# A two-layer transformer kernel: stacked rows of the second layer spread over zeroed 128-row tiles, and the first batch's maxima in ten units

## What was changed

The stacked rows of part-set `u` go to partitions `u, u+5, ..., u+115` in place of 24 adjacent ones, and the three shift rows to partitions 3, 8 and 13. Both tiles are first zeroed whole by two DMAs, and the matmuls read all 128 partitions. The sixteen units of maxima become ten, of which four hold a 128-column and a 384-column block side by side, four one 512-column block, and two a 256-column block of two groups; the ring of two bank sets starts at the second unit. Matmuls whose results nothing reads are put at other places. The DMA of the ones rows moves ahead of the stacks.

```diff
-DATA = PARTS * PARTS * DH
-ROWS = DATA + PARTS
-FILL_FIRST = {0: 6, 1: 3}
-ORDER = (0, 2, 1, 3)
+STEP = 5
+SHIFT_ROWS = slice(PARTS, PARTS + STEP * PARTS, STEP)
+MAX_UNITS = (((0, 0, 0), (0, 2, P)), ((0, 3, 0),), ((1, 0, 0), (1, 2, P)), ((1, 3, 0),), ((0, 1, 0), (1, 1, 2 * P)),
+             ((2, 0, 0), (2, 2, P)), ((2, 3, 0),), ((3, 0, 0), (3, 2, P)), ((3, 3, 0),), ((2, 1, 0), (3, 1, 2 * P)))
+UNIT_ENDS = (2, 3, 5, 6, 8, 10, 11, 13, 14, 16)
-SINGLE = 5
+FILL_NORM = 6
+FILL_PROJ = 3
...
         def unit_bank(u):
-            return 4 if u >= SINGLE and u % 2 else 0
+            return 4 if u >= 2 and u % 2 == 0 else 0
...
+            sp.wait_ge(a_pv, 2 * B * H)
+            for t in (q_st, k_st):
+                sp.dma_start(t[:].rearrange("p (h n) -> p h n", n=N),
+                             zeros[:].unsqueeze(1).to_broadcast([P, B * H, N])).then_inc(s_zero, 16)
+            sp.wait_ge(k_ones, 1)
+            sp.wait_ge(s_zero, 32)
+            sp.dma_start(k_st[SHIFT_ROWS, :].rearrange("t (h n) -> t h n", n=N),
+                         ones_k[:].unsqueeze(1).to_broadcast([PARTS, B * H, N])).then_inc(s_ones, 16)
+
+            def stack_rows(u):
+                return slice(u, u + STEP * (PARTS * DH - 1) + 1, STEP)
...
                 for u in range(PARTS):
-                    at = PARTS * u * DH
-                    sp.dma_start(q_st[at:at + PARTS * DH, b * H * N:(b + 1) * H * N],
+                    sp.dma_start(q_st[stack_rows(u), b * H * N:(b + 1) * H * N],
...
+            def unread(n, bank):
+                for _ in range(n):
+                    mm(ps[:, bank, :], vi[:, 0:P], vi[:, feat(0)], start=True, stop=True)
+
             def max_unit(u):
 
-                g, q = u // NB, ORDER[u % NB]
-                n = (q + 1) * P
-                if u % NB == 0:
-                    pe.wait_ge(s_k1, g + 1)
                 if u == 0:
                     pe.wait_ge(s_raw, 2)
                     pe.wait_ge(s_v, 1)
-                elif u <= SINGLE - 1:
-                    pe.wait_ge(m_max, u)
-                elif u == SINGLE:
+                elif u == 1:
+                    pe.wait_ge(m_max, UNIT_ENDS[0])
+                elif u == 2:
                     pe.wait_ge(s_raw, 4)
                     pe.wait_ge(s_v, 2)
                 else:
-                    pe.wait_ge(m_max, u - 1)
+                    pe.wait_ge(m_max, UNIT_ENDS[u - 2])
                 bank = unit_bank(u)
-                for _ in range(FILL_FIRST.get(q, 0) if u >= SINGLE else 0):
-                    mm(ps[:, bank, :], vi[:, 0:P], vi[:, feat(0)], start=True, stop=True)
-                for k in range(4):
-                    rows = slice(32 * k, 32 * k + 32)
-                    mm(ps[:, bank + k, 0:n], qraw[0][rows, q * P:(q + 1) * P], k1m[rows, g, 0:n],
-                       start=True, stop=False)
-                for k in range(4):
-                    t = mm(ps[:, bank + k, q * P:n], identb[:], mask_qk[:], start=False, stop=True)
-                t.then_inc(m_scores, 1)
+                if u > 2:
+                    unread(3 if len(MAX_UNITS[u]) == 1 else 1, bank)
+                for g, q, at in MAX_UNITS[u]:
+                    n = (q + 1) * P
+                    pe.wait_ge(s_k1, g + 1)
+                    for k in range(4):
+                        rows = slice(32 * k, 32 * k + 32)
+                        mm(ps[:, bank + k, at:at + n], qraw[0][rows, q * P:(q + 1) * P], k1m[rows, g, 0:n],
+                           start=True, stop=False)
+                    for k in range(4):
+                        t = mm(ps[:, bank + k, at + q * P:at + n], identb[:], mask_qk[:], start=False, stop=True)
+                    t.then_inc(m_scores, 1)
 
             pe.wait_ge(k_rest, 4)
             max_unit(0)
-            max_unit(1)
+            unread(FILL_NORM, 6)
             norm_T(7)
+            unread(FILL_PROJ, 6)
             project_qkv(1)
-            for u in range(2, UNITS0):
+            for u in range(1, len(MAX_UNITS)):
                 max_unit(u)
...
-                    mm(ps[:, bank, 0:n], q_st[0:DATA, i * N + q * P:i * N + n], k_st[0:DATA, i * N:i * N + n],
+                    mm(ps[:, bank, 0:n], q_st[:, i * N + q * P:i * N + n], k_st[:, i * N:i * N + n],
...
-            pe.wait_ge(m_max, UNITS0 - 1)
-            for _ in range(FILL_WAIT):
-                mm(ps[:, 0, :], vi[:, 0:P], vi[:, feat(0)], start=True, stop=True)
+            pe.wait_ge(m_max, UNIT_ENDS[-2])
+            unread(FILL_WAIT, 4)
             shift_T(0)
...
-            max_unit(0)
+            max_piece(0, 0)
             norm_apply(7)
+            max_piece(0, 1)
             for g in range(2, G4):
                 head_keys(g)
-            for u in range(1, SINGLE - 1):
-                max_unit(u)
             values(1)
-            for u in range(SINGLE - 1, UNITS0):
-                max_unit(u)
+            for u in range(1, len(MAX_UNITS)):
+                for k in range(len(MAX_UNITS[u])):
+                    max_piece(u, k)
```

More of the change, by code:

```diff
@@ L47 @@
 PARTS = 3
-DATA = PARTS * PARTS * DH
-ROWS = DATA + PARTS
-assert ROWS <= P
+STEP = 5
+SHIFT_ROWS = slice(PARTS, PARTS + STEP * PARTS, STEP)
 G4 = 4
@@ L235, in build @@
             ["hi", "r", "mid", "lo", "v", "ones", "yq", "raw", "k1"])
-        k_ones = sem("k_ones")
+        k_ones, s_zero = sem("k_ones"), sem("s_zero")
         k_head4 = sem("k_head4")
@@ L362, in _ @@
                 for u in range(PARTS):
-                    at = PARTS * u * DH
-                    sp.dma_start(k_st[at:at + PARTS * DH, b * H * N:(b + 1) * H * N],
+                    sp.dma_start(k_st[stack_rows(u), b * H * N:(b + 1) * H * N],
                                  scr_k[b, u:u + PARTS].rearrange("t (d h) n -> (t d) (h n)", d=DH))\
                         .then_inc(s_stk["k%d" % b], 16)
-            sp.wait_ge(k_ones, 1)
-            sp.dma_start(k_st[DATA:ROWS, :].rearrange("t (h n) -> t h n", n=N),
-                         ones_k[:].unsqueeze(1).to_broadcast([PARTS, B * H, N])).then_inc(s_ones, 16)
             for b in range(B):
@@ L375, in _ @@
                 sp.wait_ge(m_scr, 16 * (b + 1))
-                sp.dma_start(q_st[DATA:ROWS, b * H * N:(b + 1) * H * N].rearrange("t (h n) -> t h n", h=H),
+                sp.dma_start(q_st[SHIFT_ROWS, b * H * N:(b + 1) * H * N].rearrange("t (h n) -> t h n", h=H),
                              scr_m[b].rearrange("(t h) n -> t h n", t=PARTS)).then_inc(m_row, 16)
@@ L1178, in max_scores @@
                     if i == H:
-                        pe.wait_ge(m_max, UNITS0 - 1)
+                        pe.wait_ge(m_max, UNITS0)
                     else:
                         pe.wait_ge(m_max, UNITS0 + NB * (i - H) + q + 1 - ring)
-                    mm(ps[:, bank, 0:n], q_st[0:DATA, i * N + q * P:i * N + n], k_st[0:DATA, i * N:i * N + n],
+                    mm(ps[:, bank, 0:n], q_st[:, i * N + q * P:i * N + n], k_st[:, i * N:i * N + n],
                        start=True, stop=False)
@@ L1202, in scores_T @@
                     bank, at = [(2, 0), (3, 0), (4, 0), (3, N - P)][k]
-                    t = mm(ps[:, bank, at:at + n], k_st[0:ROWS, i * N + k * P:i * N + (k + 1) * P],
-                           q_st[0:ROWS, i * N + k * P:(i + 1) * N], start=True, stop=True)
+                    t = mm(ps[:, bank, at:at + n], k_st[:, i * N + k * P:i * N + (k + 1) * P],
+                           q_st[:, i * N + k * P:(i + 1) * N], start=True, stop=True)
                     if k != 1:
@@ L1653, in _, with max_piece @@
             nm0 = nm[:, 0].rearrange("p (q k g) -> p q g k", q=NB, g=G4)
-            def max_unit(u):
-                g, q = u // NB, ORDER[u % NB]
+            def max_piece(u, k):
+                g, q, at = MAX_UNITS[u][k]
                 bank = unit_bank(u)
-                dve.wait_ge(m_scores, u + 1)
-                nc.vector.tensor_reduce(nm0[:, q, g, :], ps[:, bank:bank + 4, 0:(q + 1) * P], AX.X, ALU.max, negate=True)\
-                    .then_inc(m_max, 1)
+                dve.wait_ge(m_scores, UNIT_ENDS[u])
+                nc.vector.tensor_reduce(nm0[:, q, g, :], ps[:, bank:bank + 4, at:at + (q + 1) * P], AX.X, ALU.max,
+                                        negate=True).then_inc(m_max, 1)
             gate(0, 0)
```

## What the kernel has to compute

```python
def _attend(q, k, v, mask):
    logits = jnp.einsum('bhqd,bhkd->bhqk', q, k) * scale
    if mask is not None:
        logits = jnp.where(mask, logits, jnp.asarray(NEG_INF, logits.dtype))
    w = jax.nn.softmax(logits.astype(jnp.float32), axis=-1).astype(q.dtype)
    return jnp.einsum('bhqk,bhkd->bhqd', w, v)

nx = _ln(x, ln1_scale, ln1_bias)
qkv = nx @ W_qkv
...
ctx = _attend(q, k, v, causal)
x = x + jnp.transpose(ctx, (0, 2, 1, 3)).reshape(B, L, D_MODEL) @ W_self_out
# then cross-attention to the first layer's context, and a feed-forward
```

## Where the time went without the edit

| what | value |
| --- | --- |
| measured time, median of 3 | 455.12 us (453.81 to 456.69) |
| profiled execution, time and span | 454.23 us, 452.5 us |
| PE busy | 338.7 us, 75% |
| DVE busy | 319.5 us, 71% |
| ACT busy | 256.5 us, 57% |
| DMA | 18.41 MB, mean 41 GB/s |

### Profiler output for the unedited kernel

How to read it: one execution, slowest core, us unless ns; L and a number is a source line. 1 busy time by engine, 2 the same in 40 slices (tenths; PEclk the granted TensorE clock), 3 DMA queues, 4 the chain that set the end, 5 groups by cost and what they waited for, 6 DMA issues and landing times.

```text
span 452.5 us, 8961 instructions
## 1 busy us (share of the span) xinstructions
PE 338.7 (75%) x3112; PEld 208.9 (46%) x3137; DVE 319.5 (71%) x599; ACT 256.5 (57%) x571; POOL 161.8 (36%) x249
## 2 busy tenths in 40 slices
PE   3677676777757760455889769989989996898796
PEld 1244444544544550344645534444434444566564
DVE  5698999899999969889465737887740308566430
ACT  2387887798759822567533330025668874677432
POOL 4056567488766642323300530003324430000000
PEclk9798989899989855855599978999989999999889
DMA  7418531000000000000000487600000000000001
GB/s 200 128 49 240 178 99 22 0 2 1 2 1 0 2 1 0 0 1 1 0 2 1 129 158 177 144 17 0 2 11 0 1 2 0 1 1 3 0 1 46
DMA packets 16506, 18.41 MB, mean 41 GB/s; under 512 B 1404, under 2 KB 15918, under 8 KB 16174
## 3 DMA queue, kind: packets, MB, share of 16 engines
q1 hardware_dynamic: 16452, 17.89, 15.4%
q10 hardware_dynamic: 16, 0.00, 0.0%
HBM read 9.43 MB, written 3.77 MB: 29 GB/s over the span
## 4 chain that ended last, share of the span: by engine, by line
PE 41%; DVE 31%; issue 11%; ACT 10%; POOL 4%; DVEq 1%; POOLq 0%; ACTq 0%
DVE nmax L1488 8%; PE ps L1217 4%; PE ps L1110 3%; DVE nm L1659 3%; PE ps L1203 3%; DVE share L1501 3%; PE ps L858 3%; PE ps L1182 3%; DVE xmax L1579 3%; PE ps L1158 2%; ACT arena L601 2%; PE ps L1355 2%; PE ps L1013 2%; PE ps L884 2%; PE ps L1297 2%
## 5 line engine op out<-in xcount | busy, mean ns | idle before, releaser
L431 POOL TENSOR_SCALAR share<-arena,prec 128x512 f16<-128x512 f32 x128 | 90.5, 707 | 57.2 <-ACT prec L593 51.0
L601 ACT ACTIVATE arena<-ps,nmax 128x512 f32<-128x512 f32 x128 | 86.9, 685 | 31.4 <-DVE nmax L1488 31.0
L1488 DVE TENSOR_REDUCE nmax<-ps 128x2 f32<-128x1024 f32 x64 | 77.7, 1215 | 4.8 <-PE ps L951 4.6
L951 PE MATMUL ps<-k_st,q_st 128*128 128x512 bf16 x108 | 42.8, 416 | 15.3 <-ACT arena L601 13.6
L518 POOL TENSOR_SCALAR_AFFINE_SELECT arena<-arena 128x256 f32<-128x256 f32 x64 | 24.6, 409 | 75.3 <-ACT arena L747 75.3
L418 POOL TENSOR_TENSOR rstd<-vareps,neghalf 128x4 f32<-128x4 f32 x12 | 12.1, 1012 | 98.2 <-DVE vareps L1404 98.1
L964 PE MATMUL ps<-ident,share 128*128 128x128 f16 x512 | 42.2, 230 | 5.9 <-POOL share L431 5.4
L1501 DVE TENSOR_SCALAR share<-ps 128x1024 bf16<-128x1024 f16 x64 | 43.5, 679 | 2.5 <-PE ps L964 2.4
L964 PEld LDWEIGHTS ps<-ident,share 128*128 128x128 f16 x512 | 35.2, 103 | 15.8 <-issue 6.7
L976 PE MATMUL ps<-vi,share 128*128 128x8 bf16 x512 | 22.9, 168 | 19.2 <-DVE share L1501 18.1
L1701 DVE TENSOR_REDUCE nm<-ps 128x128 f32 (+1 forms) x64 | 28.3, 487 | 7.8 <-PE ps L1184 6.8
(11 more groups left out here) (202 smaller groups left out, 694.8 us busy)
## 6 DMA issues: line engine op xcount, KB each, us to landing
q_st<-scr_q SPq DMA_DIRECT2D x6, 384.0 KB
k_st<-scr_k SPq DMA_DIRECT2D x6, 384.0 KB
k_st<-zeros SPq DMA_DIRECT2D x1, 2048.0 KB, 12.6
k_st<-zeros SPq DMA_DIRECT2D x1, 1536.0 KB, 7.9
scr_i<-q_st SPq DMA_DIRECT2D x2, 384.0 KB, 2.6
scr_k<-share SPq DMA_DIRECT2D x5, 128.0 KB, 2.4
scr_k<-arena SPq DMA_DIRECT2D x5, 128.0 KB, 7.8
x<-in_x SPq DMA_DIRECT2D x2, 256.0 KB, 3.1
```

The lines of the kernel that those rows point to most:

```text
L431: w = pool.tensor_scalar(p16[:, r, j, q, :], pexp[:, r, j, q, :], prec[:, j, q:q + 1], H16, ALU.mult, ALU.add)
L601: nc.scalar.activation(pexp[:, r, j, q, :], ps[:, 2 * j + q, :], ACT.Exp, bias=nmax[:, j, q:q + 1], accum_out=psums[:, j, q:q + 1]).then_i ...
L951: mm(ps[:, 2 * j + q, :], q4[:, b, t, at:at + P], k_z[:, b, t, g, :], start=True, stop=True).then_inc(a_scores, 1)
L1488: nc.vector.tensor_reduce(nmax[:, j, :], ps[:, 2 * j:2 * j + 2, :], AX.X, ALU.max, negate=True)\
```

## Measured

Change in run time: -2.5%.

| | before | after |
| --- | --- | --- |
| median | 455.25 us | 444.65 us (441.8 to 446.96, 4 runs) |
| ratio | | 0.9751, 95% interval 0.9706 to 0.9797 |
| profiled execution, time and span | 454.23, 452.5 us | 443.75, 442.0 us |
| DMA moved | 18.41 MB | 26.79 MB |

Each has four runs here. The interval of the ratio reaches from about 441.9 to 446.0 us, so the distance to the range is small against the spread of the runs.

What follows compares the result with a forecast made beforehand. Between 254 and 303 us the later of the first batch's maxima and the second batch's row transfers was to bound; maxima end about 7.5 us sooner, summed as 455.1 − 7.3 = 447.8 us. Predicted 448.0 us, range 445.5 to 452.0.

Steps and rivals of the forecast that it cites:

- Projection at full clock: Second batch's projection, 260.55 to 265.80 us: unread matmuls keep the clock up, giving 2.6 us, transposes ahead some 0.3 more.
- The slower end: PE stays at 0.5, each unit takes some 4.1 us, 1.6 too many, seven times: about 459 us; slower 0.04.
- Units of the maxima: First batch's maxima from 263 us: nine units of about 2.5 us PE over 2.4 us DVE, ending near 287.2.
- Landing of the rows: Second-batch stacking transfers: spread rows write faster; at 200 GB/s the last stack lands near 285 us, under the maxima.
- the cap: Stacking transfers at the old 147 GB/s, thinning out only at 293 us, would limit the gain to near 3.3 us.
- Matmuls over 128 rows: Matmul time over 128 rows instead of 72 was expected unchanged.
- Zero fills: Zeroing, 8 MB, some 50 us, lies ahead of 250.84 us, where the queue slept for 182.5 us.

## Looking back

### Why the prediction was right in direction and too small in size

**The main cause: two branches that ended together, both shortened.** The batch-1 maxima start when batch 0's maxima are done and batch 1's stacked rows have landed. In the kernel before, both ended within about 1.5 us of each other: the maxima and their transposes let PE start at 296.3 us, and the first issue of stacked rows at 257.65 us plus the 37.3 to 38.1 us measured for adjacent rows gives an estimate of 294.9 to 295.8 for the landing. The change shortened the first by 9.2 us (from DVE's last residual add ahead of the change to its cast behind the maxima: 40.94 to 31.72 us) and the second by about 8 us (from the first issue of stacked rows to the first product that reads them: 37.3 and 38.1 us with adjacent rows, 29.4 us spread). Neither does it alone. With the new units over adjacent rows, 72 and 75 partitions read, the ratio was 1.0013 (0.9971 to 1.0054), PE idling 8.26 us for the rows. With spread rows under the old units the first batch-1 reduction stood where it had stood (42.76 against 42.71 us behind the add); that kernel was at 0.9946 (0.9905 to 0.9987) through stretches behind it. Together the start came 8.5 us earlier, and the kernel went to 0.9751 (0.9706 to 0.9797).

**Projection at full clock: right.** The prediction put 2.6 us on the second batch's projection and 0.3 on the transposes ahead of it, from keeping PE busy with unread matmuls. The projection went from 3.75 + 1.50 to 1.95 + 1.05 us with the clock at 1.00 (2.4 GHz). Without those nine unread matmuls it took 3.75 us for its first part again and the maxima ended 2.8 us later; the kernel took 447.13 us in place of 444.65. The slower end that the prediction named, PE staying at 0.5, did not come: the clock was 1.00 in every window of 5 us from 255 to 305 us.

**Units of the maxima: right mechanism, a term mis-sized.** The prediction took a unit with its unread matmuls as about 2.5 us of PE, a little more than DVE's 2.4, by charging each unread matmul 0.37 us. That is the time of one matmul from start to end; they overlap, and ten of them took 2.33 us, 0.23 each. A single unit took 2.22 us, not 2.6, so DVE set the pace: 21.28 us for its last 14 reductions, which belong to nine units (2.36 each), with 0.41 us idle. On PE the nine units took 262.51 to 282.91 us, 20.4 us where nine times 2.5 make 22.5, and the reductions went on for 2.4 us behind them. The maxima ended 1.5 us earlier, counted from the add, than forecast (31.72 against 287.2 − 254.02 = 33.2). The forecast's own sum is not closed either: from 263 us nine units of 2.5 end at 285.5, and the further 1.7 us to 287.2 are not explained; nor is the way from 294.96 − 287.2 = 7.8 us to the 7.5 and then the 7.3 that were taken off.

**Landing of the rows: two steps missed.** The prediction read the fall of the DMA rate at 293 us as the landing of adjacent rows, and so put the cap that they set at 3.3 us. With adjacent rows under the new units, 72 and 75 partitions read, PE in fact started only 0.8 us earlier than before and then ran at the half clock that its 8 us of idling had brought, which took that back and 0.9 us more. It also expected the spread rows by 285 us; they let PE start at 287.38, 0.64 us after it was ready. The direction was right: 229 GB/s in 280 to 285 us where 147 were seen before, and 144 and 164 with adjacent rows under the new units. Some 4 of the 8 us come earlier than the prediction looked, in the first batch's rows and the copies queued behind them: the second batch's stacked rows are issued 16.0 us behind the first batch's, against 20.1 in the kernel before. By the Trainium skill (SBUF — State Buffer, "Door 1: The DMA port swizzle") the rate goes with how many ports the partitions reach, at 27.2 GB/s each: 6 ports for 24 adjacent partitions make an estimate of 163 GB/s. The traces agree with that for adjacent rows (143 to 164 GB/s in windows of 5 us between 280 and 290 us, though single windows of 2 us read up to 186), if one transfer at a time is under way, which was not shown; for spread rows they show that the rate rises, and no run here reached a limit of all ports.

**Matmuls over 128 rows: the step that failed was to put this term at nothing.** One such matmul does take the same time (a 512-column product 0.38 us at full clock either way). But the kernel before, with nothing changed but zeroed tiles, earlier ones rows and 128 partitions read, measured 0.9968 (0.9942 to 0.9995), and its control with 72 and 75 partitions 1.0009 (0.9976 to 1.0042). With the new units over adjacent rows the same pair is 0.9976 (0.9935 to 1.0016) and 1.0013 (0.9971 to 1.0054). The intervals overlap in each pair, and both pairs point to some 0.4%, a little under 2 us. That is likely where the 1.5 us come from that the change gained behind the start of the batch-1 maxima and that the sum did not hold. How it comes about stays open. The clock of the kernel before fell to 0.50 for some 3 us behind the second shift transposes and stayed at 1.00 in all five profiles that read 128 partitions, and 1.3 of the 1.5 us lie in that stretch (22.2 to 20.9 us). But one kernel that read 72 and 75 partitions kept its clock there too, and with 128 partitions read as the only difference the profile gains 0.8 us there and 1.1 us in a late stretch that takes 10.9 us in some profiles and 11.8 to 12.1 in others, with 128 partitions read in kernels of both kinds.

**Zero fills: right that they cost nothing, too dear as a price.** 8 MB went out from 164 us on and were done when the next transfer was issued at 196 us, 32 us where some 50 were expected; they and the earlier ones rows, with 72 and 75 partitions read, measured 1.0009.

The sum: of the 9.2 us that batch 0's maxima gained, 2.8 are the clock, by the run without the nine unread matmuls, and the rest, 6.4, goes to the units, which no run changed alone. Less 0.7 for the wait on rows that is 8.5 us, where 7.3 were forecast; with 1.5 us behind it that makes 10.0 of the measured 10.6. So of the 3.3 us beyond the forecast 1.2 lie in the stretch that was forecast, in the units, and 1.5 behind it, where the forecast had nothing. The last 0.6 have no place; 0.4 us of the profiles' difference lie ahead of the add, where executions vary by more than that.

### What to carry to other kernels

Where two branches meet, price each from its own rows to its own landing before either is shortened: a change to one is worth only the slack to the other, and here one alone was worth nothing at the join and the other 0.8 us at most, while both gave 8.5. Price back-to-back matmuls by the row of a whole series, divided by its count (2.33 us for ten), not by the mean of one (0.38 us). A wait that leaves PE idle for microseconds can be paid twice, once as the wait and once in the clock after it: here 8.26 us of idling were followed by windows at 0.50.

### What the runs showed of the hardware that was not expected

- A transfer's bytes thin out before its waiter is freed: with adjacent rows, 128 partitions read and the ones rows already written, the DMA share was 0.60 in 292 to 294 us and 0.02 in 294 to 296, and PE started at 295.21.
- Rows five partitions apart cost more to issue: three stack transfers took 2.18 to 2.50 us of SyncE's queue, three adjacent ones 1.11 to 1.27.
- PE that idled for 8.26 us fell to 0.50 and still stood there at 298 to 300 us, though it had begun to work again at 296.73.
- Matmuls over 128 partitions, with zero rows among the data, had the granted clock at 1.00 behind the second shift transposes in five profiles of five; over 72 and 75 partitions, at the same duration of each, it fell in two of three. With one profile of each kernel that is a hint and no proof.
- The same late work, untouched by any edit, took 11.8 to 12.1 us in five profiles and 10.9 in three. PE's mean clock over 424 to 436 us was 0.72 in one of the first kind and 0.86 in one of the second, so a difference of 1 us between two single profiles can lie there.
